# First layer of an attention stack: reciprocals spread by transfers, and projections moved into slots 2 and 3

## The chip, the core and the metric

The kernel runs on one core of a Trainium2 chip. The metric is the device time of one execution in microseconds; lower is better. Engine names: TensorE (PE in the profile, its weight loads PEld), VectorE (DVE), ScalarE (ACT), GpSimd (POOL), and SyncE (SP), which issues nearly all transfers.

## The reference, cut to what matters

Four parts follow each other on x of 8 batches x 256 rows x 160: a first cross-attention with 20 heads of width 8, then a layer of self-attention, a cross-attention and a feed-forward part. The change is in the first layer alone. Per batch it computes

```python
q = split(x @ Wq.T)                                  # 20 heads, 8 wide
out_text = softmax(q @ k.T * scale) @ v              # 77 text keys
out_ip = softmax(q @ k_ip.T * scale) @ v_ip          # 435 image keys
out = (merge(out_text) + merge(out_ip)) @ Wo.T + bo + x
```

## The kernel before, in words

The first layer is `narrow_attention_layer`. Its work is cut into 40 groups: 8 batches (`B`) of five groups (`GROUPS`), each of four heads. A step t handles three groups at once, in a pipeline written out by hand: the scores of group t (for the maxima), the turned scores and exponentials of group t - 2 (`T_LAG`), and the weighted sums of group t - 3 (`V_LAG`). Each step has four slots s = 0 to 3, and every engine runs its `part(t, s)` in that order. Below, u is the step's place in its batch (t mod 5).

TensorE (`part`, L1765): turned scores of group t - 2 (`turned_scores`, L1581) in every slot, into one PSUM buffer `pst` that ScalarE's exponential (L1828) reads, so that the two take turns; in slots 0 and 2 two score products each (`score`, L1563) into two buffers `pscores`, each of which waits until VectorE has taken the maximum from the one it overwrites; in slots 0 and 2 half of the weighted sums of group t - 3 (`weighted_sums`, L1682) into bank `px`; in slot 2 the turn (a transpose) of the maxima of group t - 1 (`turn_max`, L1719) into bank `pj`. Steps before 3 and from 35 on issue one score product per slot instead.

In the slots that are left stand the projections of the next batch (`project`, L1646): queries "q", keys "ip", "text" and "rest", and values "v0" to "v3". `EARLY` and `PLAN` (L1420 to L1424) say by hand in which step and slot. Where a slot 1 or 3 has none, `fill` (L1699) issues four matmuls whose result nobody uses. `px_uses` and `pj_uses` number the uses of the two banks, and waits are on those numbers.

VectorE (`part`, L2047): in each slot a maximum of group t (`maximum`, L1965, two reduces), in slot 2 after it `place_max` (L1975), which adds the turned maxima to the queries; the next step's turned scores wait for it.

The softmax denominators come as extra columns of the weighted sums. ScalarE copies the sums from `px` to `sums` (`copy_sums`, L1837, slot 2); SyncE moves the denominators of a group into 8 rows of `den` (`move_dens`, L1518); VectorE inverts 40 rows of a batch in two halves (`invert`, L1981). To multiply, TensorE spreads each reciprocal over its 16 rows with a product by a 0/1 matrix `spread` (`spread_recip`, L1729), in three parts "s0", "s1", "s2" of 2, 2 and 1 groups, and VectorE multiplies each part by `sums` into `ot` (`multiply`, L1991). Then TensorE computes the output of both row tiles in slot 1 of u = 2 ("out", `output`, L1735) and VectorE adds it to `xs` (`add_output`, L1998). For the last batch `spread_last`, `multiply_last`, `output_last` and `add_last` do this between the parts of step 3 of the next layer (L2404 to L2408, L2521 to L2526).

SyncE (`step`, L1547) loads the inputs of batch b + 2 at u = 0, moves denominators, and from u = 2 on stacks the keys and queries of the next batch with 33 transfers. POOL (`step`, L2120) computes low parts of "text", "rest" and "q" (`low`, L2089), rounds stacks (`round_stack`, L2100), splits the inputs of batch b + 2 at u = 3 and adds the bias rows at u = 4.

Of the kernel before, what the change touches and what calls it, by code (L numbers as in the profile page):

```python
# [15 lines left out]
TEXT = 77  # L16
# [1326 lines left out]
def narrow_attention_layer(nc, ctx, places, tag, xs, ident, dram, x_t, ctx_t, load_first, first_in, next_norm):  # L1343
# [23 lines left out]
    spread = sb("spread", [P, GROUPS, P], FP32)  # L1367
# [34 lines left out]
    recip_done = sem("recip_done")  # L1402
# [9 lines left out]
    def here(g):  # L1412
# [7 lines left out]
    EARLY = {(0, 0): ("v3", 0), (0, 1): ("ip", 1), (0, 2): ("v0", 1), (1, 0): ("v1", 1), (1, 1): ("text", 1),  # L1420
             (2, 3): ("q", 1), (3, 1): ("v2", 1), (3, 3): ("rest", 1), (4, 1): ("v3", 1)}
    FILLED = {(0, 3): 8, (1, 2): 4, (1, 3): 8, (2, 0): 4, (2, 1): 6, (2, 2): 4}
    PLAN = {(0, 1): "ip", (0, 3): "text", (1, 1): "q", (1, 3): "rest", (2, 3): "v0", (3, 1): "v1", (3, 3): "v2",
            (4, 1): "v3"}  # L1424

    def projected(t, s):

        if t == ALL - 5:
            return ("norm", s // 2) if s % 2 else None
        if t < GROUPS:  # L1430
            return EARLY.get((t, s))
        b, u = divmod(t, GROUPS)
        if (u, s) == (2, 1) and 0 <= b - 2 < B - 1:
            return ("out", b - 2)
        if (u, s) == (4, 3) and 0 <= b - 1 < B - 1:
            return ("s0", b - 1)
        return (PLAN[u, s], b + 1) if (u, s) in PLAN and b + 1 < B else None


    def in_pj(use):  # L1440
        what, m = use
        return not (what == "v3" and m == 0 or what in ("v0", "v1") and m == 1)


    def finished(t):

        b, k = divmod(t - 2 * GROUPS + 1, GROUPS)
        return (("s0", "s1", "s2")[k], b) if k in (1, 2) and 0 <= b < B - 1 else None


    SUMS_OF = [slice(0, 2), slice(2, 4), slice(4, GROUPS)]
    last_banks = [px, pj, px]
# [16 lines left out]
    for t in range(STEPS0):  # L1469
        for s in range(4):  # L1470
# [4 lines left out]
            if s == 3 and finished(t):  # L1475
                px_uses[finished(t)] = len(px_uses)
# [3 lines left out]
            elif use and use[1] == 1:  # L1480
                px_uses[use] = len(px_uses)

    def sync(sp):
# [40 lines left out]

        def begin():
# [18 lines left out]
            for place, name in ((spread, "spread"), (wo, "wo"), (bo_rows, "bo_rows")):  # L1544
# [1138 lines left out]
```

## Time and profile before

| | us |
|---|---|
| device time, median of 3 runs (1508.15 to 1509.23) | 1508.31 |
| span of the profiled execution, first to last instruction | 1506.5 |
| median less that span | 1.8 |

The profile gives no other time for its execution than the span. Its page lists busy time by engine, the chain of work that ended last (followed back from the last instruction), and groups of instructions. The timeline view lists instructions in order of time: start in us from the span's start, us, engine, line, operation, output<-inputs, shape, count, and in brackets idle time ahead of it with what ended it. Neighbours of one kind are merged in a row ("x16"). Ends of matmuls are modelled, so rows of TensorE can overlap. The first layer fills the span up to about 330 us.

### The profile page before, as it was taken

To read this page: it belongs to the slowest core of one execution; us is meant where nothing else is said; L and a number is where in the kernel's file an instruction comes from. 1 tells how busy PE (TensorE), PEld (TensorE's weight loads), DVE (VectorE), ACT (ScalarE), POOL (GpSimd) and SP (SyncE) were. 2 spreads that over 40 slices of the span, in tenths; PEclk is the share of its full clock that TensorE was granted. 3 is DMA by queue.
4 is the path that set the end of the run, shared out by engine and by line. 5 is a ranking of instruction groups with operands and counts; after the bars stand their busy time and mean duration, and the time that the engine had idled before them with its cause. 6 is when DMAs were issued, how large, how long until landed. Compare 5 with 4: busy or idle time off the path is not lost.

```text
span 1506.5 us, 40914 instructions
## 1 busy us (share of the span) xinstructions
PE 1476.8 (98%) x17986; PEld 1166.3 (77%) x17986; DVE 1077.0 (71%) x1509; ACT 780.4 (52%) x1079; POOL 445.2 (30%) x393
## 2 busy tenths in 40 slices
PE   9899999999999999999999999999999999999999
PEld 7566666567888888888787878878888888788799
DVE  7678878866777777776677676767767677676666
ACT  4667766764555455654354444444444454443344
POOL 4433346431222223542132222222222222222300
PEclk9999999999999999999999999999999999999999
DMA  4322232200000200011010100001010020000000
GB/s 141 119 63 63 62 115 52 89 3 23 2 2 2 98 2 7 2 30 30 23 30 2 29 2 19 12 1 30 2 29 2 2 76 2 2 2 2 1 14 22
DMA packets 27212, 45.53 MB, mean 30 GB/s; under 512 B 7392, under 2 KB 15520, under 8 KB 26656
## 3 DMA queue, kind: packets, MB, share of 16 engines
q1 hardware_dynamic: 27040, 42.96, 9.7%
q8 instruction: 141, 2.31, 0.7%
q14 instruction: 31, 0.25, 0.1%
HBM read 29.51 MB, written 1.31 MB: 20 GB/s over the span
## 4 chain that ended last, share of the span: by engine, by line
PE 83%; DVE 5%; ACT 5%; SPq 3%; POOL 3%; issue 2%; DMA 1%; ACTq 0%; POOLq 0%; DVEq 0%
PE a_pj L1022 7%; PE a_pj L1010 6%; PE a_pj L534 5%; PE l_px L1694 4%; PE a_pv L1044 4%; PE a_px L1044 4%; PE l_pst L1592 3%; PE a_px L1062 3%; PE a_px L577 3%; PE a_pj L543 3%; PE a_pscore L950 3%; PE ff_ph L2194 3%; PE a_pst L971 3%; PE a_px L563 2%; PE a_pv L563 2%; PE a_pst L977 2%
## 5 line engine op out<-in xcount | busy, mean ns | idle before, releaser
L1295 POOL TENSOR_TENSOR a_key_sum<-a_probs 128x512 f32<-128x512 f32 x120 | 166.0, 1387 | 455.4 <-ACT a_probs L1121 455.4
L1203 DVE TENSOR_REDUCE a_negmax<-a_pscore 128x2 f32<-128x1024 f32 x160 | 195.5, 1222 | 94.4 <-PE a_pscore L950 94.1
L1121 ACT ACTIVATE a_probs<-a_pst 128x1024 f32<-128x1024 f32 x160 | 164.0, 1025 | 156.1 <-PE a_pst L977 155.5
L1972 DVE TENSOR_REDUCE l_negmax<-l_pscore 128x2 f32<-128x154 f32 x320 | 202.7, 684 | 50.9 <-PE l_pscore L1577 49.9
L1833 ACT ACTIVATE l_probs<-l_pst 128x1024 f32<-128x1024 f32 x160 | 163.9, 1024 | 68.0 <-PE l_pst L1592 66.4
L761 POOL TENSOR_TENSOR a_key_sum<-a_probs 128x1024 f32<-128x1024 f32 x40 | 96.9, 2423 | 216.8 <-ACT a_probs L625 216.8
L701 DVE TENSOR_REDUCE a_negmax<-a_pscore 128x4 f32<-128x1024 f32 x80 | 97.6, 1220 | 34.7 <-PE a_pscore L492 34.6
L1022 PE MATMUL a_pj<-a_wv_hi,a_ct 128*128 128x256 f32 x640 | 111.9, 287 | 1.0
L713 DVE RECIPROCAL a_recip<-a_pv 128x256 f32<-128x256 f32 x40 | 70.3, 1757 | 42.6 <-PE a_pv L568 42.5
L1228 DVE RECIPROCAL a_recip<-a_pv 128x256 f32<-128x256 f32 x40 | 70.2, 1756 | 42.5 <-PE a_pv L1053 42.5
L625 ACT ACTIVATE a_probs<-a_pst 128x1024 f32<-128x1024 f32 x80 | 81.9, 1023 | 34.8 <-PE a_pst L518 34.8
L971 PE MATMUL a_pst<-a_qh,a_kh 64*128 64x256 f32 x640 | 95.1, 291 | 0.9 <-ACT a_neg_t L1110 0.7
L1010 PE MATMUL a_pj<-a_ct,a_wk_hi 64*128 64x512 f32 x640 | 91.7, 404 | 2.2 <-DVE a_ql L1191 2.1
L1022 PEld LDWEIGHTS a_pj<-a_wv_hi,a_ct 128*128 128x128 f32 x640 | 89.6, 189 | 2.7 <-DVE a_kl L1191 2.6
L1110 ACT ACTIVATE a_neg_t<-a_pscore 128x256 fp32r<-128x256 f32 x40 | 15.4, 384 | 146.6 <-PE a_pscore L1070 146.6
L973 PE MATMUL a_pst<-a_qh,a_kl 64*128 64x256 f32 x640 | 90.7, 277 | 0.0
L975 PE MATMUL a_pst<-a_ql,a_kh 64*128 64x256 f32 x640 | 90.6, 277 | 0.0
L977 PE MATMUL a_pst<-a_neg_t,a_sel 64*128 64x256 f32 x640 | 90.6, 277 | 0.0
L1110 ACT ACTIVATE a_v<-a_pj 128x1024 f32<-128x1024 f32 x40 | 41.1, 1027 | 94.0 <-PE a_pj L1022 94.0
L1592 PE MATMUL l_pst<-l_q,l_k 32*128 32x256 f32 x640 | 79.1, 324 | 8.9 <-ACT l_probs L1833 8.4
L1592 PEld LDWEIGHTS l_pst<-l_q,l_k 32*128 32x128 f32 x640 | 48.9, 184 | 48.2 <-ACT l_probs L1833 29.0
L1694 PE MATMUL l_px<-l_probs,l_v 128*32 128x256 f32 x1280 | 86.1, 387 | 0.0
(259 smaller groups left out, 3629.3 us busy)
## 6 DMA issues: line engine op xcount, KB each, us to landing
l_ct<-in_ctx_t SPq DMA_DIRECT2D x8, 512.0 KB, 4.1
l_k_stack<-l_k_hi SPq DMA_DIRECT2D x64, 64.0 KB, 2.1
a_ct<-in_ctx_t SPq DMA_DIRECT2D x8, 512.0 KB, 4.7
a_ct<-in_ctx_t SPq DMA_DIRECT2D x16, 256.0 KB, 5.5
l_q_stack<-l_q_hi SPq DMA_DIRECT2D x80, 32.0 KB, 1.9
a_raw_wv<-in_a_wv SPq DMA_DIRECT2D x2, 1280.0 KB, 8.9
l_x<-in_x_t SPq DMA_DIRECT2D x8, 256.0 KB, 4.1
l_k_stack<-l_k_lo SPq DMA_DIRECT2D x32, 64.0 KB, 2.1
```

The source lines that it names most:

```text
L971: mm(pst[:, h, to], kh[OWN[h], kb, i, kt], qh[OWN[h], qb, i, :], start=True, stop=False)
L977: last = mm(pst[:, h, to], sel[OWN[h], i, :], neg_t[OWN[h], e % 2, :], start=False, stop=True)
L1010: last = mm(pj[:, t, :], wk[hw][OWN[t], s, u * P:(u + 1) * P], cts[b % 2][OWN[t], hc, s, :], start=k == 0, stop=k == len(C_ROWS) - 1)
L1022: last = mm(pj[:, kt // 2, (kt % 2) * STEP_COLS:(kt % 2 + 1) * STEP_COLS], cts[b % 2][:, hc, 2 * s, kt * P:(kt + 1) * P], wv[hw][:, s, u * ...
L1044: mm((pv, px)[x][t * 32:(t + 1) * 32, 0:SQ], v[:, e % 2, kt, t * D1 + x * 32:t * D1 + (x + 1) * 32], probs[:, t, kt, :], start=kt == 0, st ...
L1121: nc.scalar.activation(probs[:, 2 * i:2 * i + 2, 2 * n:2 * n + 2, :], pst[:].rearrange("p h (k q) -> p h k q", k=2), ACT.Exp, scale=SCALE) ...
L1203: nc.vector.tensor_reduce(to, pscore[:], AX.X, ALU.max, negate=True).then_inc(max_done, 1)
L1295: nc.gpsimd.tensor_tensor(key_sums[n][:, two], probs[:, two, 2 * n, :], probs[:, two, 2 * n + 1, :], ALU.add).then_inc(half_summed, 1)
L1592: last = mm(pst[:, h, i * SQ:(i + 1) * SQ], k4[rows, u, kt * P:(kt + 1) * P], q4[rows, u, :], start=True, stop=True)
L1694: last = mm(px[j * ROWS:(j + 1) * ROWS, 0:SQ], vs[m % 2][:, kt, GROUP * u + j, :], probs[g % 2][:, j, kt, :], start=kt == 0, stop=kt == KT ...
L1833: nc.scalar.activation(probs[g % 2][:, 2 * pair:2 * pair + 2, 2 * n:2 * n + 2, :], pst[:].rearrange("p h (k q) -> p h k q", k=2), ACT.Exp, ...
L1972: last = nc.vector.tensor_reduce(to[:, :, k], pscores[s % 2][:, :, keys], AX.X, ALU.max, negate=True)
```

## The change

- The spread products on TensorE, their matrix and its load are gone. Instead SyncE issues, for batch b at step 5(b + 2), five transfers (`spread_recips`) that write each of the 8 reciprocal rows of a group to 16 rows of `rb`. They wait for the batch's reciprocals and for the product of the batch before; they stand behind `load_inputs` and ahead of `move_dens`.
- The products of `rb` and `sums` go from VectorE to POOL (`multiply`, at the end of POOL's step of u = 1, two instructions of 512 and 768 columns), except for the last batch, where VectorE keeps them. `copy_sums` of u = 0 groups now waits for `multiplied`.
- VectorE inverts in four pieces of 64 columns: slot 3 of u = 3, slots 1 and 3 of u = 4, slot 1 of the next u = 0. The last batch keeps two halves.
- The weighted sums stand in slots 0 and 1, with `copy_sums` in slot 1; every projection of a running batch stands in slot 2 (values and "text", into `px`) or 3 ("ip", "q", "rest", into `pj`); the output is cut into its two row tiles "out0" and "out1", in slot 3 of u = 3 and u = 4. Fills stand in slots 2 and 3.
- ScalarE reads "ip", "q" and "rest" twice as before, but where the projection stands in slot 3 the second read follows the next step's first exponential.
- The turn of the maxima stays in slot 2 on TensorE; VectorE's `place_max` is now ahead of slot 2's maximum.
- The turns for the next layer's norm go to slot 3 of steps 35 and 36. SyncE waits for the last split inputs ahead of the next layer's third weight load.
- At the end, `spread_last` is SyncE's, and `multiply_last` on VectorE stands behind the next layer's `part(3, 1)`.

The core of the diff:

```diff
-    EARLY = {(0, 0): ("v3", 0), (0, 1): ("ip", 1), (0, 2): ("v0", 1), (1, 0): ("v1", 1), (1, 1): ("text", 1),
-             (2, 3): ("q", 1), (3, 1): ("v2", 1), (3, 3): ("rest", 1), (4, 1): ("v3", 1)}
-    PLAN = {(0, 1): "ip", (0, 3): "text", (1, 1): "q", (1, 3): "rest", (2, 3): "v0", (3, 1): "v1", (3, 3): "v2",
-            (4, 1): "v3"}
+    EARLY = {(0, 0): ("v3", 0), (0, 1): ("ip", 1), (0, 2): ("v0", 1), (1, 0): ("text", 1), (1, 2): ("v1", 1),
+             (2, 3): ("q", 1), (3, 2): ("v2", 1), (3, 3): ("rest", 1), (4, 2): ("v3", 1)}
+    PLAN = {(0, 2): ("v3", 0), (0, 3): ("ip", 1), (1, 2): ("text", 1), (1, 3): ("q", 1), (2, 2): ("v0", 1),
+            (2, 3): ("rest", 1), (3, 2): ("v1", 1), (3, 3): ("out0", -2), (4, 2): ("v2", 1), (4, 3): ("out1", -2)}
+    LAST_PLAN = {(ALL - 5, 3): ("norm", 0), (ALL - 4, 3): ("norm", 1),
+                 (ALL + 2, 1): ("out0", B - 2), (ALL + 2, 3): ("out1", B - 2)}
...
+        def spread_recips(m):
+            sp.wait_ge(recip_done, m + 1)
+            wait(sp, multiplied, m)
+            for u in range(GROUPS):
+                place = rb[0][:, u, :] if u < 2 else rb[1][:, u - 2, :]
+                rows = recip[u * DENS:(u + 1) * DENS, :]
+                sp.dma_start(place, rows.rearrange("s (o q) -> s o q", o=1).broadcast_to(
+                    [DENS, P // DENS, SQ])).then_inc(spread_in, 16)
...
+            if u == 0 and b >= 2:
+                spread_recips(b - 2)
...
-            if s in (0, 2) and here(t - V_LAG):
-                weighted_sums(t - V_LAG, s // 2)
+            if s < 2 and here(t - V_LAG):
+                weighted_sums(t - V_LAG, s)
             if s == 2 and here(t - 1):
                 turn_max(t - 1)
-            if s == 3 and finished(t):
-                finish(*finished(t))
             if projected(t, s):
                 project(*projected(t, s))
-            elif s % 2 and V_LAG <= t < ALL and not (s == 3 and finished(t)):
+            elif s >= 2 and V_LAG <= t < ALL:
                 fill(t, s)
...
             if u == 0 and m > 1:
-                act.wait_ge(px_read, px_uses["s2", m - 2] + 1)
+                act.wait_ge(multiplied, m - 1)
...
+            if s == 2 and here(t - 1):
+                place_max(t - 1)
             if here(t):
                 maximum(t, s)
-            if s == 2 and here(t - 1):
-                place_max(t - 1)
...
+        def multiply(m):
+            pool.wait_ge(spread_in, DENS_IN * (m + 1))
+            if m > 0:
+                pool.wait_ge(pj_ready, pj_uses["out1", m - 1] + 1)
+            for us, place in ((slice(0, 2), rb[0]), (slice(2, GROUPS), rb[1])):
+                last = nc.gpsimd.tensor_tensor(ot[:, us, :], place[:], sums[:, m % 2, us, :], ALU.mult)
+            last.then_inc(multiplied, 1)
...
             own["part"](3, 0)
             first["invert_last"]()
+            own["part"](3, 1)
             first["multiply_last"]()
-            own["part"](3, 1)
             first["add_last"]()
```

## Rows read from the trace of the kernel before

**Rows 1.** The page, the chain that ended last, by engine.

```profile
PE 83%; DVE 5%; ACT 5%; SPq 3%; POOL 3%; issue 2%; DMA 1%; ACTq 0%; POOLq 0%; DVEq 0%
```

**Rows 2.** Timeline of ScalarE: first exponential of steps 5, 10, 35 and 40.

```profile
51.53 1.02 ACT L1833 ACTIVATE l_probs<-l_pst 128x1024 f32<-128x1024 f32 x1 [0.74 <-PE l_pst L1592]
...
92.22 1.02 ACT L1833 ACTIVATE l_probs<-l_pst 128x1024 f32<-128x1024 f32 x1 [0.74 <-PE l_pst L1592]
...
285.71 1.02 ACT L1833 ACTIVATE l_probs<-l_pst 128x1024 f32<-128x1024 f32 x1 [0.91 <-PE l_pst L1592]
...
323.29 1.02 ACT L1833 ACTIVATE l_probs<-l_pst 128x1024 f32<-128x1024 f32 x1 [0.74 <-PE l_pst L1592]
```

**Rows 3.** Timeline of step 19: exponentials of slots 0, 2, 3 and the next.

```profile
162.58 1.02 ACT L1833 ACTIVATE l_probs<-l_pst 128x1024 f32<-128x1024 f32 x1 [0.47 <-PE l_pst L1592]
...
165.82 1.02 ACT L1833 ACTIVATE l_probs<-l_pst 128x1024 f32<-128x1024 f32 x1 [0.38 <-PE l_pst L1592]
...
167.86 1.02 ACT L1833 ACTIVATE l_probs<-l_pst 128x1024 f32<-128x1024 f32 x1 [0.39 <-PE l_pst L1592]
...
169.63 1.02 ACT L1833 ACTIVATE l_probs<-l_pst 128x1024 f32<-128x1024 f32 x1 [0.75 <-PE l_pst L1592]
```

**Rows 4.** Timeline of TensorE in slot 2 of step 19.

```profile
165.28 0.38 PE L1592 MATMUL l_pst<-l_q,l_k 32*128 32x256 f32 x2 [0.29 <-ACT l_probs L1833]
...
165.94 1.07 PE L1694 MATMUL l_px<-l_probs,l_v 128*32 128x256 f32 x16
166.95 0.44 PE L1726 MATMUL l_pj<-identity,l_negmax 128*128 128x128 f32 x2
```

**Rows 5.** Timeline of TensorE: "q", output, "v0", "v1", "ip", each in one piece.

```profile
140.19 1.21 PE L1602 MATMUL l_pj<-l_nt,l_wq 128*128 128x256 f32 x8
...
148.25 2.98 PE L1738 MATMUL l_pj<-l_wo,l_ot 128*128 128x160 f32 x20
...
153.78 1.15 PE L1615 MATMUL l_pj<-l_wc,l_ct 128*128 128x320 f32 x6
...
164.09 0.90 PE L1615 MATMUL l_pj<-l_wc,l_ct 128*128 128x160 f32 x6
...
171.13 1.66 PE L1609 MATMUL l_pj<-l_ct,l_wc 128*128 128x512 f32 x6
```

**Rows 6.** Timeline of VectorE: a reciprocal, the addition of the turn, a maximum.

```profile
161.91 0.93 DVE L1987 RECIPROCAL l_recip<-l_den 40x128 f32<-40x128 f32 x1
...
167.42 0.42 DVE L1979 TENSOR_TENSOR l_q<-l_q,l_pj 128x256 fp32r<-128x256 f32 x1
167.76 1.28 DVE L1972 TENSOR_REDUCE l_negmax<-l_pscore 128x2 f32<-128x154 f32 x2
```

**Rows 7.** The page, groups of instructions: a POOL addition of two inputs.

```profile
L1295 POOL TENSOR_TENSOR a_key_sum<-a_probs 128x512 f32<-128x512 f32 x120 | 166.0, 1387 | 455.4 <-ACT a_probs L1121 455.4
```

**Rows 8.** Timeline of SyncE: first and last stack of one batch.

```profile
154.03 0.51 SPq L1516 DMA_DIRECT2D l_k_stack<-l_k_hi  x1
...
176.12 0.59 SPq L1500 DMA_DIRECT2D l_q_stack<-l_q_lo  x1
```

**Rows 9.** The page, DMA issues: count, KB each, us from issue to landing.

```profile
l_k_stack<-l_k_hi SPq DMA_DIRECT2D x64, 64.0 KB, 2.1
...
l_x<-in_x_t SPq DMA_DIRECT2D x8, 256.0 KB, 4.1
```

**Rows 10.** Timeline of TensorE: its wait in step 5.

```profile
56.16 2.16 PE L1609 MATMUL l_pj<-l_ct,l_wc 128*128 128x512 f32 x6 [3.05 <-POOL l_nt L2067]
```

**Rows 11.** Windows: us, busy us of PE, PEld, DVE, ACT, POOL, granted clock, DMA.

```profile
50.00:100.00 50.00, 44.59 (x434) 26.87 (x432) 36.18 (x59) 33.03 (x48) 23.23 (x33) 0.97 0.24 64
```

**Rows 12.** Timeline at the layer's end: last reciprocals, last output.

```profile
355.06 1.74 DVE L1987 RECIPROCAL l_recip<-l_den 40x128 f32<-40x128 f32 x2
...
360.88 2.98 PE L1738 MATMUL l_pj<-l_wo,l_ot 128*128 128x160 f32 x20
```

**Rows 13.** Timeline of POOL: the low part of "q".

```profile
181.37 1.28 POOL L2067 TENSOR_TENSOR l_q_lo<-l_q_lo,l_q_hi 128x512 fp32r<-128x512 f32 x1 [1.80 <-ACT l_q_lo L1793]
```

More of the change, by code:

```diff
@@ L1426, in projected @@
     def projected(t, s):
-        if t == ALL - 5:
-            return ("norm", s // 2) if s % 2 else None
         if t < GROUPS:
             return EARLY.get((t, s))
+        if (t, s) in LAST_PLAN:
+            return LAST_PLAN[t, s]
         b, u = divmod(t, GROUPS)
[L1433 to L1437, printed above, removed]
+        if (u, s) not in PLAN or t >= ALL:
+            return None
@@ L1440, in in_pj @@
+        what, later = PLAN[u, s]
+        first = 0 if later < 0 else 2
+        return (what, b + later) if first <= b + later < B else None
     def in_pj(use):
         what, m = use
[L1442 to L1452, printed above, removed]
+        return what[0] != "v" and not (what == "text" and m > 1)
@@ L1670, in project @@
                 return
-            if what == "out":
-                pe.wait_ge(px_read, px_uses["s2", m] + 1)
-                for qt in range(QT):
-                    last = output(qt, pj)
-                last.then_inc(pj_ready, 1)
+            if what in ("out0", "out1"):
+                if m == 0:
+                    pe.wait_ge(small_in, 32)
+                pe.wait_ge(multiplied, m + 1)
+                output(int(what[3]), pj[:, 0:C]).then_inc(pj_ready, 1)
                 return
@@ L1853, in take @@
                 take_values(int(what[1]), m, px).then_inc(px_read, 1)
+                return
+            if what == "text":
+                bank, ready, read, use = (pj, pj_ready, pj_read, pj_uses) if m == 1 else (px, px_ready, px_read, px_uses)
+                act.wait_ge(ready, use[what, m] + 1)
+                for u in range(GROUPS - 1):
+                    wait(act, stacked[u], MOVES[u] * (m - 1))
+                copy(k_n["hi"][m % 2][:, 0:TEXT], bank[:, 0:TEXT])
+                copy(k_n["lo"][m % 2][:, 0:TEXT].bitcast(FP32), bank[:, 0:TEXT]).then_inc(read, 1)
                 return
@@ L1914, in part @@
                 exp(t - T_LAG, s)
-            if s == 2 and here(t - V_LAG):
+            if s == 1 and here(t - V_LAG):
                 copy_sums(t - V_LAG)
-            if s == 0 and projected(t - 1, 3) and projected(t - 1, 3)[0] == "rest":
-                take_rest(projected(t - 1, 3)[1], "lo")
-            if projected(t, s) and projected(t, s)[0] == "rest":
-                take_rest(projected(t, s)[1], "hi")
-            elif projected(t, s) and projected(t, s)[0] not in ("out", "s0"):
-                take(*projected(t, s))
+            before = projected(t - 1, 3) if s == 0 else None
+            if before and before[0] in ("ip", "q", "rest"):
+                take_halves(*before, "lo")
+            use = projected(t, s)
+            if use and use[0] in ("ip", "q", "rest"):
+                take_halves(*use, "hi")
+                if s != 3:
+                    take_halves(*use, "lo")
+            elif use and use[0] not in ("out0", "out1"):
+                take(*use)
         return dict(begin=begin, part=part)
+    PIECES = [3, 5, 7, 9]
     def vector(dve):
@@ L2089, in low @@
         def low(what, m):
-            pool.wait_ge(pj_read, pj_uses[what, m] + 1)
+            read, uses = (pj_read, pj_uses) if in_pj((what, m)) else (px_read, px_uses)
+            pool.wait_ge(read, uses[what, m] + 1)
             if what == "text":
@@ L2404, in _ @@
             own["part"](3, 0)
-            first["spread_last"]()
             own["part"](3, 1)
```

190 lines of the change are left out of this document (80 added, 110 removed), and 2 rows, old and new, of the table AT.

## Prediction

> **What bounds the kernel now.** I read the chain of waits first, then ScalarE's timeline of the first layer, then TensorE's and VectorE's timelines of single steps, then POOL's and SyncE's queues. The chain lies on TensorE for 83% [rows 1], but inside the first layer that is only half the truth. ScalarE's exponentials mark the steps: one batch of five steps takes (285.71 - 92.22) / 5 = 38.70 us, batch 1 takes 92.22 - 51.53 = 40.69 and batch 7 takes 323.29 - 285.71 = 37.58 [rows 2]. Inside a step without extra work the first two slots take (165.82 - 162.58) / 2 = 1.62 us each, the third 2.04 and the last 1.77, in all 7.05 [rows 3]. 1.62 is a floor: the exponential (1.02) reads the one score buffer, and the turned scores (0.5) that refill it start only when it is done. All that a batch takes beyond 20 x 1.62 = 32.4 us is slots in which TensorE has too much, 6.3 us. So a TensorE instruction costs nothing in a slot with room, and its full time in a full slot.
>
> What a slot holds is in [rows 4]: turned scores and two pairs of scores 165.94 - 165.28 = 0.66, half of the weighted sums 1.0, the turn of the maxima 0.4. In [rows 5] stand the projections: the 512-column ones ("ip", "rest") 1.66, "q" 1.21, "v0" 1.15, the other values 0.90 ("text" is like them), and the output 2.98 in one piece.
>
> **The change, part by part.**
>
> *Slots.* The halves of the weighted sums go to slots 0 and 1, where nothing else is put: turned scores, scores and a half are 0.66 + 1.0, as in slot 0 now, which runs at 1.62 [rows 3, 4]. Slot 2 gets 0.66 + 0.4 for the turn + 0.85 for values or text (0.90 less the overlap of neighbours) = 1.9, with "v0" 2.15. Slot 3 gets 0.45 of turned scores and: "ip" or "rest" 1.6, so 2.05; "q" 1.2, which fits the present 1.77; half an output 1.5, so 1.95. The batch: u = 0: 3.24 + 1.9 + 2.05 = 7.19; u = 1: 3.24 + 1.9 + 1.77 = 6.91; u = 2: 3.24 + 2.15 + 2.05 = 7.44; u = 3 and 4: 3.24 + 1.9 + 1.95 = 7.09 each.
>
> *The turn in slot 2, added ahead of the third maximum.* VectorE now waits for the turn before its last two maxima, which are queued behind that wait; the next step's second pair of scores waits for the fourth maximum, and TensorE's half of the weighted sums is queued behind it. From the start of slot 2: turn at 0.66; addition 167.42 - 166.95 = 0.47 later; third maximum 167.76 - 167.42 = 0.34 later; two maxima of 1.28 [rows 4, 6]: the end is at 4.03. Then 0.3 to the weighted sums, 1.07 for them, 1.62 of slot 1: slot 2 returns after 7.0 us. The sums above are at or over this but for u = 1, which I raise to 7.05. A batch: 7.19 + 7.05 + 7.44 + 7.09 + 7.09 = 35.86, or **2.84 less, 14.2 us over batches 2 to 6**. The added wait lasts as long as the gap that VectorE has anyway. The unknown is whether the turn, which now follows short scores and not 1.0 us of weighted sums, is issued at once; I take 0 to 0.3 us a step, and 0, since no row shows TensorE idle ahead of it.
>
> *Reciprocals.* The spread products leave TensorE and the three products of spread and sums leave VectorE. In exchange: four reciprocals of 64 columns in place of two of 128 (0.93 each [rows 6], about 0.5 apiece), and two additions in place of one; both stand behind the fourth maximum or in the gap before the turn, and I cost them at nothing; without that gap they would be about 0.5 in a step. POOL multiplies 512 and 768 columns a batch: 1.39 for 512 [rows 7], 3.4 in all, off the path unless late (rival 2). SyncE issues five more transfers. Its 33 stack moves take from 154.03 to 176.7 [rows 8], 0.69 each, 22.7; five more are 3.4 us in a batch of 36, and the seven other moves fit beside them. The new wait for the reciprocals stands ahead of the sums' moves and the next stacks; SyncE comes to it late, behind the stacks of step 2 on, so it holds nothing. The other new wait on SyncE, for the last split inputs ahead of the next layer's third weight, is over by then (those splits are three steps earlier). The two turns for the next layer's norm move by two and four slots into slots with room: nothing.
>
> *Batch 1.* Its second slot now waits 3.05 us for POOL's split inputs [rows 10], and runs slowly after it. "ip" moves two slots later, past the wait: 7.06 + 7.05 + 7.44 + 7.05 + 7.05 = 35.65, **5.0 less**. It would stay if POOL were 3 us later too, but its queue up to there is unchanged.
>
> *Batches 0 and 7.* Batch 7 has no projections of a next batch, drops the spread products, and has half an output in each of its last two steps: 6.9 + 6.63 + 6.63 + 7.1 + 7.1 = 34.4, **3.2 less**. Batch 0: 0.4 less, 0 to 0.8.
>
> *The end of the layer.* Now VectorE's last reciprocal ends at 355.06 + 1.74 = 356.80, TensorE spreads, and it starts the last output at 360.88 [rows 12]. After: five issues, the last 4 x 0.65 = 2.6 later; its 128 KB land between the 2.1 us of 64 KB and the 4.1 us of 256 KB [rows 9], I take 3.1; VectorE's two products of 1280 columns 1.7 (five additions of 256, 0.34 apart [rows 6]). The output starts at 364.2, **3.4 later**. TensorE has only 1.4 us of its own work to put there, so it stands still for some 6 us. The stall of [rows 10] cost clock: the mean granted clock from 50 to 100 us is 0.97 [rows 11], that is 3 us at 1.2 GHz in place of 2.4, at most 1.5 us of work lost. I add that here, **1.5**, and 0.5 for steps 40 and 41, whose second half keeps less TensorE work beside ScalarE's copies. Together 5.4 lost, 3 to 9.
>
> The Trainium skill ("DMA: Bandwidth & Descriptors", on why a DMA increments its semaphore by 16) says that a transfer runs on the largest number of engines up to sixteen that divides the slowest dimension of both its sides; here that is eight source rows, so eight engines. By that rule I would take the 4.1 us of 256 KB for the landing, and the forecast would be 1 us longer. No row shows such a transfer.
>
> **Sum.** 14.2 + 5.0 + 3.2 + 0.4 - 5.4 = 17.4 us less. The profiled execution has a span of 1506.5 us; the median of the runs is 1508.3, 1.8 more, which I keep. 1508.3 - 17.4 = **1490.9, say 1491 us**, alone 1485 to 1497.
>
> **Rivals.** *1. VectorE's loop sets the step.* If the turn comes 0.3 us later than I put it, the loop is 7.3, and nearly every one of the 35 steps from batch 1 on pays up to 0.3: some 9 us back, 1500. For it: the sums for u = 1, 3 and 4 are within 0.1 us of the loop. Against it: VectorE's busy time in a step is about 5.5 of 7.1. Chance 0.15.
>
> *2. POOL's products come too late; slower.* ScalarE's copy of sums in slot 1 of u = 3 now waits for POOL's products of the batch two before. POOL reaches them only after the low part of "q": "q" is read by 2.1 us into u = 2 (165.82 - 165.28 = 0.54, an exponential of 1.02 and half as long for a copy of half the columns [rows 3, 4]), 1.28 for its low part [rows 13], no more than that for two casts of one input (an estimate from the same row), 3.4 for the products: 8.1, or 0.6 into u = 3. The copy is due at 1.62 + 0.54 + 1.02 = 3.2 there, so 2.6 us are spare. Each microsecond beyond is paid six times (batches 2 to 7); from 2.6 + 17.4 / 6 = 5.5 us late on the kernel is slower than now. That needs transfers landing some 11 us later than worked out, or POOL's products at nearly three times 3.4. At 7 us late: 1508.3 - 17.4 + 6 x 4.4 = 1517. Chance 0.08.
>
> *3. The gains are given back.* ScalarE's reads of the projections delay the exponentials behind them by 0.25 us in each of the ten slots 2 and 3 of a batch, and the end costs 9 us: 17.4 - 5 x 2.5 - 3.6 = 1.3 us are left, 1507. Against it: the second copy of "ip", "q" and "rest" moves behind the next exponential, where 1.62 - 1.02 = 0.6 us are free. Chance 0.04.
>
> The forecast has 0.73. About 0.2% (3 us) is what a measurement of this kernel can tell from no change. Faster: forecast and rival 1, 0.88; within it 0.04; slower 0.08. The range reaches over the end's bounds and to rival 1: **1484 to 1502**.
>
> **What would show it.** Right: exponentials of one batch 35.7 to 36.2 us apart; slots 0 and 1 at 1.62; no wait of TensorE on POOL near 56 us; TensorE idle some 6 us before the last output, at a lower granted clock. Wrong: the second score pair of a step idle behind the fourth maximum by 0.3 or more; ScalarE's copy of sums waiting for POOL; a batch over 37 us.

## The result, and the profile after

| | before | after |
|---|---|---|
| median of 20 runs, us | 1507.75 | 1502.41 |
| lowest to highest | 1506.49 to 1509.23 | 1498.96 to 1513.83 |
| span of the profiled execution | 1506.5 | 1499.2 |

By the medians the changed kernel is 5.3 us faster, where 17.4 were forecast, and 0.4 us outside the range. The ratio of the means is 0.9975 (3.7 us), 95% interval 0.9963 to 0.9987. The changed kernel's own runs spread over 15 us, with a mean granted clock of 0.983 (1513.8 us) to 0.994 (1499.0); this spread belongs to the finding and comes back below.

The chain of waits lies on TensorE as before [rows 1]:

```profile
PE 84%; ACT 6%; DVE 5%; POOL 2%; issue 1%; DMA 1%; SPq 0%; ACTq 0%; POOLq 0%; DVEq 0%
```

The time is found stage by stage. ScalarE's timeline of the changed kernel, first exponentials of steps 5, 10, 35 and 40 (as in [rows 2]), and the last one of the layer:

```profile
50.37 1.02 ACT L1810 ACTIVATE l_probs<-l_pst 128x1024 f32<-128x1024 f32 x1 [0.74 <-PE l_pst L1598]
...
85.86 1.03 ACT L1810 ACTIVATE l_probs<-l_pst 128x1024 f32<-128x1024 f32 x1 [0.74 <-PE l_pst L1598]
...
266.11 1.02 ACT L1810 ACTIVATE l_probs<-l_pst 128x1024 f32<-128x1024 f32 x1 [1.25 <-PE l_pst L1598]
...
302.46 1.02 ACT L1810 ACTIVATE l_probs<-l_pst 128x1024 f32<-128x1024 f32 x1 [1.02 <-PE l_pst L1598]
...
321.76 1.03 ACT L1810 ACTIVATE l_probs<-l_pst 128x1024 f32<-128x1024 f32 x1 [0.60 <-PE l_pst L1598]
```

Up to step 40 the changed kernel is 323.29 - 302.46 = 20.8 us ahead. In the kernel before, the last exponential of the layer is this one:

```profile
338.71 1.03 ACT L1833 ACTIVATE l_probs<-l_pst 128x1024 f32<-128x1024 f32 x1 [0.32 <-PE l_pst L1592]
```

So the lead there is 17.0; the last output starts at 351.80 instead of 360.88 [rows 12], so 9.1 are left; when it ends 7.4, and at the end of the span 7.3. Of the 20.8 us, 13.4 were lost again within 54 us. The end of the layer, from the timelines of VectorE, SyncE and TensorE:

```profile
337.62 1.75 DVE L1974 RECIPROCAL l_recip<-l_den 40x128 f32<-40x128 f32 x2
...
339.40 7.04 SPq L1526 DMA_DIRECT2D l_rb<-l_recip  x5
...
350.09 1.56 DVE L1998 TENSOR_TENSOR l_ot<-l_rb,l_sums 128x512 f32<-128x512 f32 x2 [9.02 <-DMA l_rb<-l_recip]
...
351.80 4.66 PE L1732 MATMUL l_pj<-l_wo,l_ot 128*128 128x160 f32 x20 [11.05 <-DVE l_ot L1998]
357.04 1.07 PE L563 MATMUL a_pv<-a_probs,a_v 128*32 128x256 f32 x16 [0.58 <-DVE xs L2005]
```

TensorE stands still for 11.05 us. The five issues take SyncE 7.04 us, 1.41 each in the mean, but they are not alike. SyncE's timeline one issue at a time, with the load behind them:

```profile
339.40 0.65 SPq L1526 DMA_DIRECT2D l_rb<-l_recip  x1
340.10 0.64 SPq L1526 DMA_DIRECT2D l_rb<-l_recip  x1
340.79 2.01 SPq L1526 DMA_DIRECT2D l_rb<-l_recip  x1
342.85 2.35 SPq L1526 DMA_DIRECT2D l_rb<-l_recip  x1
345.25 1.19 SPq L1526 DMA_DIRECT2D l_rb<-l_recip  x1
346.48 1.63 SPq L467 DMA_DIRECT2D a_wo<-in_a_wo  x1
```

The same load in the kernel before:

```profile
349.85 0.43 SPq L467 DMA_DIRECT2D a_wo<-in_a_wo  x1
```

The first two spread transfers are issued as fast as a stack move (0.59 [rows 8]); the three behind them, and a load of quite another form, are held up. The reader starts at 350.09, 4.84 us after the last issue began and 3.65 after it ended. The output then takes 4.66 us, not 2.98 [rows 12]. The windows show why (us, busy us of PE, PEld, DVE, ACT, POOL, granted clock, DMA share, GB/s):

```profile
274.00:280.00 6.00, 5.49 (x56) 3.37 (x58) 4.76 (x9) 5.40 (x8) 0.95 (x2) 1.00 0.42 71
280.00:284.00 4.00, 4.00 (x40) 1.71 (x33) 1.83 (x3) 2.71 (x4) 0.12 (x1) 0.57 0.26 59
...
311.00:318.00 7.00, 7.00 (x60) 4.01 (x62) 1.06 (x1) 2.88 (x4) 3.56 (x4) 0.52 0.13 31
...
345.00:351.80 6.80, 0.00 (x0) 0.03 (x1) 1.56 (x2) 0.00 (x0) 0.00 (x0) 0.50 0.59 167
351.80:355.30 3.50, 3.50 (x13) 3.50 (x14) 0.00 (x0) 0.00 (x0) 0.00 (x0) 0.50 0.06 26
```

The granted clock is at half (1.2 GHz) in three stretches: in step 37, in steps 40 and 41, and in the wait with the output behind it. The six us ahead of the first had TensorE busy for 5.49. In the profiled execution of the kernel before there was one such stretch in the layer, behind the stall of [rows 10]:

```profile
57.00:60.40 3.40, 3.40 (x24) 1.75 (x26) 0.89 (x2) 1.87 (x3) 1.65 (x3) 0.51 0.20 45
```

### The profile page after: what moved, and what is told of

It reads as the page before. It is cut to its first block, busy times and chain, and to the rows that moved or that the text cites. A ratio compares the mean times of both kernels' runs of the same rounds, so it can differ in the third digit from the quotient of the medians.

```text
span 1499.2 us, 40828 instructions
## 1 busy us (share of the span) xinstructions
PE 1461.1 (97%) x17914; PEld 1160.4 (77%) x17914; DVE 1062.3 (71%) x1508; ACT 784.1 (52%) x1079; POOL 466.5 (31%) x406
## 4 chain that ended last, share of the span: by engine, by line
PE 84%; ACT 6%; DVE 5%; POOL 2%; issue 1%; DMA 1%; SPq 0%; ACTq 0%; POOLq 0%; DVEq 0%
PE a_pj L1022 8%; PE a_pj L1010 7%; PE a_pj L534 5%; PE l_pst L1598 4%; PE a_pv L1044 4%; PE a_px L1044 4%; PE l_px L1694 3%; PE a_px L1062 3%; PE a_px L577 3%; ACT l_probs L1810 3%; PE a_pj L543 3%; PE a_pscore L950 3%; PE ff_ph L2180 3%; PE a_pst L971 3%; PE a_px L563 2%; PE l_pscore L1583 2%
## 5 line engine op out<-in xcount | busy, mean ns | idle before, releaser
L1960 DVE TENSOR_REDUCE l_negmax<-l_pscore 128x2 f32<-128x154 f32 x320 | 198.2, 682 | 19.1 <-PE l_pscore L1583 19.0
L701 DVE TENSOR_REDUCE a_negmax<-a_pscore 128x4 f32<-128x1024 f32 x80 | 97.7, 1221 | 37.1 <-PE a_pscore L492 36.9
```

Source lines behind the costliest of these rows:

```text
L701: nc.vector.tensor_reduce(to, pscore[:].rearrange("p h (q k) -> p h q k", q=QT), AX.X, ALU.max, negate=True).then_inc(max_done, 1)
L1960: last = nc.vector.tensor_reduce(to[:, :, k], pscores[s % 2][:, :, keys], AX.X, ALU.max, negate=True)
```

## The experiments

The theory (A) is that the end of the layer ate the gain: the wait for the spread reciprocals, the clock that falls in it, and the emptied steps 40 and 41. The rivals are that the next layer would have lost that time anyway (B), that the loss is mostly clock (C), and that VectorE's loop or the clock inside the layer took it (V, E). All ratios are against the kernel before, run beside them (1507.9 to 1508.4 us); "less" and "more" are differences of medians to the changed kernel's 1502.41.

**The last output made later.** In the layers' common program:

```diff
-            own["part"](3, 0)
-            own["part"](3, 1)
-            first["output_last"]()
-            own["rest"](3)
-            for d in range(4, S1):
+            for d in range(3, S1):
                 own["part"](d, 0)
                 own["part"](d, 1)
+                if d in (5, 6):
+                    first["output_last"](d - 5)
                 own["rest"](d)
```

Each call makes one row tile, in `px[:, 256:416]`. VectorE's `multiply_last` follows `own["part"](4, 1)`, and one `add_last` each follows `own["rest"]` of steps 5 and 6.

> The changed kernel's last output is taken out of the wait: VectorE multiplies the last batch in step 4 of the next layer, TensorE makes the two halves of the output in steps 5 and 6, in columns of bank 6 that are free until step 8. Theory A (the end of the layer ate the gain: TensorE waits 11.05 us for the spread reciprocals, and the half clock from 345.0 to 355.3 us follows from that wait): the wait goes, no half clock near 345 to 355, weighted sums of the next layer begin some 16 us earlier, less the 3.0 us of output that come later: 12 to 13 us less than the changed kernel, 1489 to 1491 us. Theory B (the next layer has nothing to put in that place, since its first steps hang on ScalarE and VectorE): the wait turns into smaller waits in the next layer, at most 4 us are won, 1498 us or more.

Measured: 1490.46 us (1487.24 to 1491.11), ratio 0.9885 [0.9871, 0.9899], 12.0 less than the changed kernel. TensorE's timeline and the window behind step 3:

```profile
355.87 1.63 PE L1733 MATMUL l_px<-l_wo,l_ot 128*128 128x160 f32 x10
...
365.24 1.62 PE L1733 MATMUL l_px<-l_wo,l_ot 128*128 128x160 f32 x10
...
340.00:370.00 30.00, 28.25 (x440) 23.60 (x434) 23.62 (x30) 12.56 (x16) 9.98 (x6) 1.00 0.18 48
```

Neither half has a wait ahead of it, and the 30 us window has TensorE busy for 28.25 at full clock (18.37 at 0.83 in the changed kernel). So the next layer had work for that place: B falls.

**The last batch spread by products again.** The matrix comes back for the last batch, loaded into the place of `rb0` behind the product of batch 6; TensorE spreads, VectorE multiplies from PSUM in three parts:

```diff
-            for us, place in ((slice(0, 2), rb[0]), (slice(2, GROUPS), rb[1])):
-                last = nc.vector.tensor_tensor(ot[:, us, :], place[:], sums[:, (B - 1) % 2, us, :], ALU.mult)
...
+            for k, us in enumerate(SUMS_OF):
+                n = us.stop - us.start
+                dve.wait_ge(last_ready, k + 1)
+                nc.vector.tensor_tensor(ot[:, us, :], last_banks[k][:, 0:n * SQ].rearrange("p (u q) -> p u q", u=n),
+                                        sums[:, (B - 1) % 2, us, :], ALU.mult).then_inc(last_done, 1)
```

> For the last batch alone the reciprocals are spread by products with the spread matrix again (loaded late, into the place of the first batches' spread reciprocals), and VectorE multiplies from PSUM in three parts; batches 0 to 6 stay with transfers. Theory A: the output starts some 22 us after the layer's last exponential as in the kernel before, and not 30; no half clock near 345 us: 7.9 + 1.7 = 9 to 10 us less than the changed kernel, 1492 to 1494 us. Theory B (what is lost before the output is made up by the next layer in either kernel): 1500 us or more.

Measured: 1494.11 us (1489.50 to 1495.68), ratio 0.9900 [0.9884, 0.9915], 8.3 less. From the timelines of VectorE and TensorE:

```profile
340.86 1.74 DVE L1995 RECIPROCAL l_recip<-l_den 40x128 f32<-40x128 f32 x2
...
346.51 2.98 PE L1740 MATMUL l_pj<-l_wo,l_ot 128*128 128x160 f32 x20
```

From the reciprocals' end (342.60) to the output 3.9 us, where transfers need 12.4 (339.37 to 351.80), and the output is at full clock. What the transfers cost at the end is thus shown from both sides: 8.3 by giving them back, 12.0 by hiding them and the output's own chain with them (medians of five and four runs).

**The wait filled.** Products without use (256 columns, into `px`) on TensorE in the wait, 64 and in a second kernel 94, to part the waiting from the clock:

```diff
+            own["keep_busy"](64, first["free_bank"])
             first["output_last"]()
```

> 64 products without use, of 256 columns each, stand on TensorE in the wait before the last output; nothing else changes. It parts the price of the wait from that of the clock. Theory A: the output still starts about 30 us after the last exponential of the layer, but at full clock: it takes 2.98 us and not 4.66, and the next layer's first sums are as quick as later ones: 1.7 to 2.5 us less than the changed kernel, about 1500 us. Theory C (most of the loss is clock): 5 us less or more, 1497 us or below. If the half clock is not set off by the wait: no change, 1502 us.

> As with 64 products without use in the wait before the last output, but 94 of them: 64 took 7.93 us and left TensorE standing for 3.43, and the clock fell 2.8 us into that. 94 take 11.6 us, so nothing is left to stand. If the half clock there comes from standing still: no half clock before the output, which takes 2.98 us and not 4.66, and the sums behind it are quick: 1.7 to 2.5 us less than the changed kernel, 1500 us. That would leave 8 to 9 us of the end's loss to the waiting alone. If the clock falls for another cause: 1502 us.

Measured: 1501.92 us with 64 (ratio 0.9966 [0.9951, 0.9981]), 1503.27 with 94 (0.9956 [0.9944, 0.9968]); neither is told apart from the changed kernel. The traces say more than the medians. TensorE with 64:

```profile
344.10 7.93 PE L599 MATMUL l_px<-a_wq_hi 128*128 128x256 f32 x64
355.46 5.70 PE L1738 MATMUL l_pj<-l_wo,l_ot 128*128 128x160 f32 x20 [3.43 <-DVE l_ot L2008]
```

and with 94:

```profile
353.01 11.53 PE L599 MATMUL l_px<-a_wq_hi 128*128 128x256 f32 x94
364.50 2.98 PE L1738 MATMUL l_pj<-l_wo,l_ot 128*128 128x160 f32 x20
368.07 1.07 PE L563 MATMUL a_pv<-a_probs,a_v 128*32 128x256 f32 x16 [0.58 <-DVE xs L2015]
```

Behind a stand-still of 3.43 us the output ran at half clock; with none left it took 2.98. From the begin of the wait to the next layer's first sums it is 15.1 us, where the changed kernel has 357.04 - (351.80 - 11.05) = 16.3. So the clock is some 1.2 to 1.7 us of what the wait before the output costs, and the waiting the rest: C falls. The medians cannot show so little: the seven runs with 94 spread from 1498.7 to 1511.9 us, and the slowest of them, the profiled one, had 27 us at half clock in steps 37 to 39. The Trainium skill ("TensorE: Matmul & The Clock Gate", Part 1) says that the clock goes to half when TensorE is idle and back when it is busy; these two traces agree. The fall in step 37 of the changed kernel is another matter: it came behind six us of which TensorE was busy for 5.49.

**Steps 40 to 42 as before.**

```diff
+    HALVES = lambda t: (0, 1) if t < ALL else (0, 2)
...
-            if s < 2 and here(t - V_LAG):
-                weighted_sums(t - V_LAG, s)
+            if s in HALVES(t) and here(t - V_LAG):
+                weighted_sums(t - V_LAG, HALVES(t).index(s))
```

> In the three steps after the last scores (40 to 42) the halves of the weighted sums stand in slots 0 and 2 again, as in the kernel before; the wait before the output stays. From the first exponential of step 40 to the last of step 41 the kernel before took 15.4 us and the changed one 19.3. Theory A (both waits for ScalarE's copies in the second half and the half clock from 310.9 to 317.7 us come from the emptied slots 2 and 3): 15.4 to 16.5 us again, no half clock there, 2.8 to 3.9 us less, 1498.5 to 1499.6 us. Theory D (these steps are longer because the clock happened to fall there): still 18 us or more in those steps where the clock falls, and within 1 us of the changed kernel.

Measured: 1499.36 us (1497.27 to 1508.25), ratio 0.9951 [0.9935, 0.9966], 3.0 less, though the interval still touches the changed kernel's. First exponential of step 40 and last of step 41:

```profile
306.42 1.02 ACT L1811 ACTIVATE l_probs<-l_pst 128x1024 f32<-128x1024 f32 x1 [1.02 <-PE l_pst L1599]
...
321.76 1.03 ACT L1811 ACTIVATE l_probs<-l_pst 128x1024 f32<-128x1024 f32 x1 [0.32 <-PE l_pst L1599]
```

15.34 us, as in the kernel before (15.42). With the sums in slots 0 and 1 these steps take 16.5 at full clock (in the runs with the late output and with 64 products) and 19.3 where the clock falls in them: 1.1 us for the sums' place, 2.8 for the clock. That the sums' place is what lets the clock fall (the second half of theory A) is not shown: with the sums in slots 0 and 1 it held in those two runs, and with the sums back in slots 0 and 2 it fell in these steps in two of the kernels below, which took 18.1 us for them (18 and 12 products).

**VectorE's addition behind the third maximum; the turn in slot 1.**

```diff
         def part(t, s):
+            if here(t):
+                maximum(t, s)
             if s == 2 and here(t - 1):
                 place_max(t - 1)
-            if here(t):
-                maximum(t, s)
```

and, in a second kernel:

```diff
-            if s == 2 and here(t - 1):
+            if s == 1 and here(t - 1):
                 turn_max(t - 1)
```

> One part undone: VectorE adds the turn behind the third maximum again, as in the kernel before; the turn stays in slot 2. In the changed kernel VectorE stands still for about 1.2 us ahead of the addition in each step, and slot 0 takes 2.05 us at u = 2 and 1.70 to 1.73 at u = 0, 1 and 4 where 1.62 is the floor. Theory V (VectorE's loop sets these slots, since the third maximum could run in that gap): the fourth maximum ends about 1 us earlier, slot 0 falls to 1.62 to 1.70 everywhere, some 0.7 us a batch, and the next layer's statistics in step 27 cost less: 3 to 5 us less than the changed kernel, 1497.5 to 1499.5 us. The forecast's step (the added wait costs nothing): within 1.5 us of it. Rival L (the addition is now late for the next step's first turned scores): slot 3 grows, slower than the changed kernel.

> TensorE turns the maxima in slot 1, behind the second half of the weighted sums, and VectorE adds the turn ahead of the third maximum as in the changed kernel. Theory V: VectorE's gap ahead of the addition closes, slot 0 falls to 1.62 to 1.70, and slot 2 with v0 falls from 2.05 to about 1.65; against that slot 1 holds 0.45 + 1.0 + 0.4 us of TensorE's work and grows from 1.62 to 1.85: per batch 0.7 + 0.4 less and 1.15 more, so within 1.5 us of the changed kernel. If slot 1 has room (as 1.62 with 1.5 us in it would allow): 5 us less, 1497 us. If the fourth maximum is not done when TensorE comes to the turn, it stands still there with the scores of slot 2 behind it: slot 1 over 2 us, slower by 5 us or more.

Measured: 1505.09 us (ratio 0.9980 [0.9970, 0.9990]) and 1507.51 (0.9996 [0.9983, 1.001]): 2.7 and 5.1 more than the changed kernel (the first interval overlaps with the changed kernel's). In the changed kernel, step 17 shows VectorE's loop: the second pair of scores (the second half of four products in 0.86 us) begins when the fourth maximum ends at 132.97 + 2.48 = 135.45, and slot 0 takes 137.48 - 135.44 = 2.04:

```profile
132.97 2.48 DVE L1960 TENSOR_REDUCE l_negmax<-l_pscore 128x2 f32<-128x154 f32 x4
...
135.15 0.86 PE L1583 MATMUL l_pscore<-l_k,l_q 32*128 32x512 f32 x4
...
135.44 1.02 ACT L1810 ACTIVATE l_probs<-l_pst 128x1024 f32<-128x1024 f32 x1
...
137.48 1.02 ACT L1810 ACTIVATE l_probs<-l_pst 128x1024 f32<-128x1024 f32 x1 [0.54 <-PE l_pst L1598]
```

With the addition behind the third maximum (ScalarE, slot 0 of step 17 and slot 3 of step 18; TensorE in that slot 3):

```profile
136.10 1.02 ACT L1810 ACTIVATE l_probs<-l_pst 128x1024 f32<-128x1024 f32 x1
137.72 1.03 ACT L1810 ACTIVATE l_probs<-l_pst 128x1024 f32<-128x1024 f32 x1
...
148.36 1.02 ACT L1810 ACTIVATE l_probs<-l_pst 128x1024 f32<-128x1024 f32 x1
148.59 1.62 PE L1732 MATMUL l_pj<-l_wo,l_ot 128*128 128x160 f32 x10 [0.27 <-DVE l_q L1967]
...
150.75 1.02 ACT L1810 ACTIVATE l_probs<-l_pst 128x1024 f32<-128x1024 f32 x1 [1.37 <-PE l_pst L1598]
```

Slot 0 is at 1.62, as V said, but slot 3 grows from 2.05 to 2.39: batch 3 takes 36.2 us, not 35.5. Rival L was right that slot 3 grows, and not why: it is the projection or half output of slot 3 that waits for the addition, because it goes to bank `pj`, from which the addition reads the turn; the next step's turned scores are late behind it. With the turn in slot 1, batch 3 takes 35.4 us (slot 1 at 1.80, slot 0 at 1.62, slot 2 with "v0" at 1.88), as the expectation's first case had it. Its time is outside that case; in the profiled execution (1511.85 us) what is lost is clock, 25 us of it in steps 37 and 38:

```profile
280.00:305.00 25.00, 24.69 (x146) 15.37 (x150) 12.14 (x21) 13.28 (x19) 17.43 (x9) 0.52 0.07 16
```

**Ten transfers for five.**

```diff
...
-                sp.dma_start(place, rows.rearrange("s (o q) -> s o q", o=1).broadcast_to(
-                    [DENS, P // DENS, SQ])).then_inc(spread_in, 16)
+                for half in range(2):
+                    to, n = slice(half * P // 2, (half + 1) * P // 2), DENS // 2
...
+                    sp.dma_start(place, rows.rearrange("s (o q) -> s o q", o=1).broadcast_to(
+                        [n, P // DENS, SQ])).then_inc(spread_in, 16)
```

> Each of the five transfers that spread the reciprocals is cut into two of half the rows (4 source rows, 64 places); the bytes stay the same. In the changed kernel SyncE takes 7.0 us for five, 1.4 each, where a move of the stacks takes 0.6. Theory P (the price goes by the rows written): 0.7 us each, 7 us in all, the wait before the output stays at 11 us: 1502 us. Theory Q (it goes by the transfer): 14 us a batch and 7 us more before the output, 1509 us or more.

Measured: 1549.69 us (1543.37 to 1553.90), ratio 1.0261 [1.0242, 1.0280]. SyncE, POOL and ScalarE around step 18:

```profile
138.21 14.28 SPq L1528 DMA_DIRECT2D l_rb<-l_recip  x10
...
156.25 3.02 POOL L2102 TENSOR_TENSOR l_ot<-l_rb,l_sums 128x512 f32<-128x512 f32 x2 [9.32 <-DMA l_rb<-l_recip]
...
159.30 0.38 ACT L1772 ACTIVATE l_sums<-l_px 128x256 f32<-128x256 f32 x1 [5.81 <-POOL l_ot L2102]
```

Half the rows cost as much as all: 1.43 us a transfer in the mean (theory Q). But again the first two are quick and those behind them are held up:

```profile
138.21 0.62 SPq L1528 DMA_DIRECT2D l_rb<-l_recip  x1
138.88 0.60 SPq L1528 DMA_DIRECT2D l_rb<-l_recip  x1
139.52 2.23 SPq L1528 DMA_DIRECT2D l_rb<-l_recip  x1
```

The mean busy share of the 16 DMA engines hints at what they wait for: it is 0.42 while the changed kernel's five transfers move (first row) and 0.21 while these ten do (second row):

```profile
341.00:348.00 7.00, 0.00 (x0) 0.00 (x0) 0.07 (x1) 1.54 (x2) 2.34 (x1) 0.79 0.42 74
...
141.00:152.00 11.00, 10.81 (x108) 6.64 (x108) 8.40 (x15) 9.13 (x15) 3.46 (x4) 1.00 0.21 50
```

In the mean that is 6.7 engines of the 16 with eight source rows and 3.4 with four (an estimate from these shares): half the rows were moved by half the engines, in the same time. So the 1.4 us read as the pace at which such transfers are moved one behind the other, and not as the price of an issue. This is read from two traces; no run tests it alone.

And the forecast's rival 2 can be seen at work: POOL's products come late, ScalarE's copy of sums waits 5.81 us for them, and a batch pays some 7 us. Part of the 7 is clock: TensorE stands for 5.10 us there, and the half output behind that takes 3.03 us instead of 1.62. In the changed kernel SyncE takes 6.88 us from 130.08 on and POOL's products run from 141.54 to 144.6, 1.2 us ahead of the copy at 145.80; once in the layer ScalarE waits for POOL, 0.3 us. Of the 2.6 us that the forecast had to spare, 1.2 were left in step 18 and none in that other one.

**Both repairs, and the light slots.** The late output and steps 40 to 42 together; then with unused products in steps 27, 32, 36 and 37 (26; 18 without those of step 32; or 12 in steps 36 and 37, with the next layer's statistics and scalings moved to other slots); then the 26 products alone on the changed kernel. The expectations count 24 and 10; the `LIGHT` tables and the traces have 26 and 12.

```diff
+    LIGHT = {(27, 1): 6, (32, 0): 8, (36, 0): 2, (36, 1): 2, (36, 3): 4, (37, 0): 2, (37, 1): 2}
...
+            if (t, s) in EXTRA:
+                fill_light(t, s)
```

> Both repairs of the end together: the last output in steps 5 and 6 of the next layer, and the weighted sums of steps 40 to 42 in slots 0 and 2. Alone they took 12.0 and 3.0 us off the changed kernel's 1502.4. If the two losses are separate (theory A): 1487 to 1488 us. If the emptier steps 40 and 41 only cost because TensorE then waits at the end: no more than the first alone, 1490 us.

> The kernel with both repairs, and 24 products without use ahead of the slots in which TensorE has little to do: 6 in step 27, 8 in step 32, 4, 4 and 2 pairs in steps 36 and 37. In the runs so far the half clock inside the layer always fell right behind one of these places (at 212 to 223 us behind step 27, at 280 to 284 us behind step 36), for 3.4 us in some runs and 27.3 in others, and runs of one kernel spread over 10 to 15 us with it, where the kernel before spreads over 4. Theory E (the lighter slots of the changed kernel let the clock fall): no half clock between 200 and 300 us, the runs lie within 4 us of each other, 1485 to 1487 us. Theory F (it falls for another cause, by chance): the same spread as without, and 0 to 2 us more for the added products.

> The kernel with both repairs; the next layer's statistics on VectorE are cut into three parts that stand in three slots of steps 27 and 28 instead of one, ScalarE's four scalings for its norm go from slot 1 of step 32 to slot 3 of step 33 and slot 0 of step 34, and 10 products without use fill steps 36 and 37. Steps 27 and 32 take 8.1 to 9.2 and 8.8 us in the changed kernel where the same steps of other batches take 7.66. Theory V (the statistics stand in VectorE's loop, which has no room for 2 us at once): step 27 falls to 7.7 to 8.2 and step 32 to 7.7, 2 us or more less than with the repairs alone, and no half clock behind step 27: 1484 to 1486 us. Rival: each part costs its own time in a loop that has no room at all, so nothing is won.

> The kernel with both repairs and the products without use, less the 8 of step 32, which made that step 10.01 us long where 8.79 is usual. Theory E (what fills the light slots keeps the clock up): no run with a half clock of tens of us, all within 4 us, and 1.2 us less than with all the products: 1486 to 1487 us. If the 8 of step 32 were what kept the clock up, or if the four even runs with them were chance: single runs at 1495 us or more again.

> The changed kernel with the 24 products without use in steps 27, 32, 36 and 37 alone, without the repairs of the end. The changed kernel's own runs spread from 1499.0 to 1513.8 us, 6 of 20 above 1507. Theory E (the light slots let the clock fall inside the layer): no run above 1506, the lowest near 1500 to 1501 (1.2 us for the products of step 32, 0.5 for the others). Theory F (chance): about 3 runs in 10 above 1507 as before.

> The kernel with both repairs and all 24 products once more, for the count of runs: its four runs lay within 1.7 us. Theory E: again all runs within 1487 to 1490 us. Theory F: some run at 1495 us or more.

| kernel | runs, us | median | ratio to before |
|---|---|---|---|
| both repairs | 1485.0, 1486.6, 1486.7, 1490.1, 1496.0, 1498.1 | 1488.40 | 0.9873 [0.9853, 0.9894] |
| and 26 products | 1487.1, 1487.5, 1488.0, 1488.8 | 1487.77 | 0.9868 [0.9854, 0.9883] |
| and 26 products, again | 1487.7, 1488.0, 1489.1, 1489.5, 1494.4 | 1489.14 | 0.9880 [0.9864, 0.9896] |
| and 18 products | 1487.6, 1488.0, 1489.4, 1493.2, 1498.7, 1498.7 | 1491.34 | 0.9896 [0.9870, 0.9921] |
| and 12, statistics moved | 1485.6, 1487.8, 1487.9, 1488.1, 1497.6 | 1487.90 | 0.9862 [0.9847, 0.9876] |
| changed kernel and 26 products | 1501.3, 1501.5, 1502.0, 1502.6, 1502.6 | 1502.04 | 0.9957 [0.9943, 0.9970] |

All with the repairs beat both kernels, by 11 us and more against the changed one. That the two repairs add up fits (1488.4, expected 1487 to 1488), but the interval overlaps with that of the late output alone. Moving the statistics and scalings shortened steps 27 (8.1 to 9.2 us, now 7.68) and 32 (8.79, now 7.67). What step 27 gave came back in steps 28 and 29, 7.97 and 7.31 us where the changed kernel has 6.95 and 7.06, and batch 5 takes 36.76 us against 36.69 in the changed kernel: for the statistics the rival was right. Batch 6 falls from 36.84 to 35.78, the 1.1 us of ScalarE's scalings. The median shows nothing of it. The 26 products alone leave the changed kernel's median where it was, and their five runs lie within 1.3 us where its twenty spread over 14.9. For the clock, the window 200 to 300 us of both repairs alone, and then with 26 products:

```profile
200.00:300.00 100.00, 95.25 (x896) 59.27 (x896) 72.88 (x132) 73.11 (x104) 62.82 (x64) 0.90 0.36 102
```

```profile
200.00:300.00 100.00, 97.52 (x996) 63.50 (x994) 78.21 (x144) 78.17 (x110) 64.36 (x65) 1.00 0.36 101
```

With 26 products one run of 14 lies over 2 us above the next lower one of its kernel (1494.4, above what theory E allowed and below what F asked for); with fewer, 6 of 17 lie at 1493 us or more, and of the changed kernel itself 6 of 20 above 1507. That speaks for theory E, that the lighter slots let the clock fall. It does not prove it. The counts are small. E's forecast for 18 products failed, with two runs at 1498.7; with 12 one run came at 1497.6. In its profiled execution the clock fell near 278.6 us, in step 36, and stayed at half for 20 us, though steps 36 and 37 had the same products as with 26 (four of them stood ahead of the fall); 18 held it there and not in step 28. And the clock also fell in steps that E does not name: from 51 to 54 us in three of the profiled executions (with 64 products, with the last batch spread by products, with both repairs) and near 80 us in two (sums of steps 40 to 42 as before, 18 products), so that batch 1 took 36.8 to 36.9 us there and not 35.5. The expectation's "always fell right behind one of these places" does not hold. Why one run of a kernel loses clock and the next does not stays open.

## Why the prediction was wrong

All terms are from the two profiled executions, whose difference is 7.3 us. That the medians differ by 5.3 is that the changed kernel's median lies 1.45 us above its profiled run and the kernel before's some 0.55 below.

| term | forecast | measured |
|---|---|---|
| batch 0 | 0.4 | 1.2 |
| batch 1 | 5.0 | 40.69 - 35.49 = 5.2 |
| batches 2 to 6 | 14.2 | 193.5 - 180.25 = 13.2 |
| batch 7 | 3.2 | 37.58 - 36.35 = 1.2 |
| end of the layer | -5.4 | -13.4 |
| sum | 17.4 | 7.4 |

- **Slots: right.** A batch without the next layer's work takes 157.11 - 121.63 = 35.48 us (35.86 forecast); slot 1 runs at 1.62. Slot 0 is at 1.62 to 1.73 but for u = 2, where the second pair of scores waits for the fourth maximum and it takes 2.05; so rival 1's loop binds by 0.4 in one step of five and by 0.1 in three others, and the forecast's 7.44 for u = 2 became 7.66. The mean of batches 2 to 6 is 36.05 because the next layer's statistics make step 27 longer by 1.2 us and its scalings step 32 by 1.1. In the kernel before they cost nothing (8.84 and 8.85 us in these steps, 8.85 in step 17); the forecast had no term for them.
- **Batch 1: right.** TensorE has no wait on POOL near 56 us.
- **Adding ahead of the third maximum: right in the choice, not free.** It was put at nothing; against the opposite experiment it costs 0.7 us a batch in slot 0, and the opposite costs 1.4 in slot 3.
- **Batch 7: mis-sized.** Its slots are light and filled with ScalarE's copies for the next layer; step 37 takes 8.27 us with the half clock from 280.2 on, 6.96 without it (in the run with the late output, where the batch takes 35.02). So of the 2.0 us that are missing 1.3 are clock.
- **The end of the layer: the step that failed.** The 13.4 are, rounded, 3.9 in steps 40 and 41, 7.9 from the last exponential to the output (351.80 - 321.76 = 30.0, before 360.88 - 338.71 = 22.2) and 1.7 in the output. Of the 7.9 the forecast had 3.4 (its own times, 364.2 - 360.88, give 3.3). It said "five issues, the last 4 x 0.65 = 2.6 later; its 128 KB land between the 2.1 us of 64 KB and the 4.1 us of 256 KB [rows 9], I take 3.1". It counted the issues and one landing, as if the five moved side by side, and put what a transfer waits for those ahead of it at nothing. Only the first two issues cost 0.65; the last began 345.25 - 339.40 = 5.85 us after the first, and its reader started 4.84 us later. From the reciprocals' end to the output it was 12.4 us, not 7.4. The price of a stack move (32 rows of 2 KB, without repetition) was carried over to a transfer that writes each source row 16 times, though no row showed one. By the Trainium skill ("DMA: Bandwidth & Descriptors", on why a DMA increments its semaphore by 16) the estimate for the landing was 4.1: the measured 4.84 is above both. That rule's eight engines, though, fit the busy share of 0.42 of 16 engines. With four source rows the gap from the last issue's end to the reader (156.25 - 152.49 = 3.76) is the same as with eight (3.65).
- **Steps 40 and 41: mis-sized**, within the same term. 0.5 was set, 3.9 were measured: with the sums gone from slot 2, TensorE stands for 1.24 and 1.36 us behind exponentials that ScalarE's copies for the next layer hold up, and 2.8 of the 3.9 are the half clock that was granted there.
- **The clock at the end: right in size.** 1.5 forecast, 1.68 on the output; but the forecast had one fall of the clock, and there were three.
- **Rival 3** had the larger end (9 us, still 4.4 too little) but for another reason beside it, reads that delay exponentials, which did not happen: slots 2 and 3 are at the forecast's times or under them, but for 0.1 at most. **Rival 2** did not happen (ScalarE waits for POOL's products once, 0.3 us). Ten transfers show its mechanism and its sign, but not its size: SyncE is 14.28 - 6.88 = 7.4 us later there, its sum for 7 us late is 1517, and 1549.69 were measured, with stretches of half clock behind each wait.

The median missed the range by only 0.4 us, and that is luck: the end was 4.4 us beyond its bound of 9, and slots that gained 5 x 0.38 = 1.9 us more than forecast made up for part of it.

## What to carry to other kernels

A transfer that takes the place of compute must be priced at the place where nothing covers it, the last batch above all: put the consumer later, behind work that is there anyway, before asking whether the transfer is fast. Several transfers in a row are priced by the pace at which they are moved, and not by the time of one issue (0.65 us alone, 1.4 in a row of five here). A price is carried over from one transfer to another only where their shapes agree. And where work is taken off TensorE, look at the granted clock of the steps that were light already: in some runs here it was at half there (8.27 us for step 37 instead of 6.96), and why is not shown.

## What was not expected of the hardware

- Of five transfers in a row that repeat rows, the first two were issued in 0.65 and 0.64 us, like a stack move (0.59); the third to fifth took SyncE 2.01, 2.35 and 1.19 us, and the load behind them 1.63 instead of 0.43. Five of 8 rows to 128 took 7.04 us and ten of 4 rows to 64 took 14.28, with a DMA share of 0.42 and 0.21.
- The clock fell behind stretches in which TensorE was far from idle (5.49 of 6.00 us busy ahead of 280 us): 3 to 27 us at half clock, mostly from steps 28 and 36 or 37 on and sometimes from step 5 or near 80 us, in some runs of one and the same kernel and not in others, 15 us between the fastest and the slowest run of the changed kernel.
